# Two stages of an eight-stage kernel: the quantised FFN in one block, and expert choice with its first list ahead of the experts and the others among them

## The edit

In the quantised FFN, loads, norm, rounding, up-product and Gelu share one block; semaphores stand for the former block ends. The x maximum is taken of the untransposed rows, x is split by token group, the output weights' scales come behind the splits, GpSimd adds the output bias to X, hidden maxima are taken over four Gelu outputs at once, and the first token group of hidden is rounded tile by tile.

```diff
+            def _(pe):
+                pe_rows(pe, 0)
+                pe_weights(pe)
+                for g in range(1, NG):
+                    pe_rows(pe, g)
+                pe_weights_back(pe)
+                pe.wait_ge(w_int_ready, NC)
+                for g in range(NG):
+                    pe.wait_ge(x_ready, g + 1)
+                    for f in range(NF):
+                        pe_up(pe, g, f)
...
             @block.gpsimd
...
+                pool.wait_ge(b_loaded, 32)
+                pool.tensor_tensor(k.X[:], k.X[:], b_out[:].unsqueeze(1).broadcast_to([P, NT, D]),
+                                   ALU.add).then_inc(bias_added, 1)
+                pool.wait_ge(max_step, 2 * NG + 1)
+                pool.partition_all_reduce(sc[:, 6:7], sc[:, 5:6], P, bass.bass_isa.ReduceOp.max).then_inc(max_step, 1)
...
+                split(0)
+                split(1)
+                low(0)
+                split(2)
+                low(1)
+                split(3)
+                v.wait_ge(w_out_loaded, 16)
+                link(v.tensor_reduce(w_amax[:, 0, :], w_out[:], AX.X, ALU.max, apply_absolute_value=True))
...
+                low(2)
+                low(3)
+                for h in range(2 * NG):
+                    g, f0 = h // 2, h % 2 * HALF
+                    v.wait_ge(gelu_done, HALF * (h + 1))
+                    v.tensor_reduce(absmax[:, h:h + 1], hidden[:, f0:f0 + HALF, g * GN:(g + 1) * GN],
+                                    AX.XY, ALU.max, apply_absolute_value=True).then_inc(max_step, 1)
...
+                round_tile(0, 0)
+                for q in range(GT):
+                    if q + 1 < GT:
+                        round_tile(q + 1, 0)
+                    round_tile(q, 1)
```

```diff
+                for n in range(STEPS):
+                    link(v.tensor_scalar(mid[:], cuts[:, n, :], low(n), None, ALU.add))
+                    link(v.tensor_tensor(over[:], keyT[:].unsqueeze(1).broadcast_to([P, CUTS, P]),
+                                         mid[:].unsqueeze(2).broadcast_to([P, CUTS, P]), ALU.is_gt))
+                    with nc.allow_low_precision("counts up to 128 are exact in bf16"):
+                        v.tensor_reduce(part[:], over[:], AX.X, ALU.add).then_inc(compared, 1)
+                    meanwhile(n)
+                    v.wait_ge(counted, n + 1)
+
+                    link(v.tensor_scalar(held[:, n % 2, 0:CUTS], pc[:, 0:CUTS], float(TOP), step_width(n),
+                                         ALU.is_ge, ALU.mult))
+                    link(v.tensor_reduce(low(n + 1), held[:, n % 2, :], AX.X, ALU.add))
...
+                pe.wait_ge(ranks_ready, 3)
+                for j in range(2):
+                    pe.matmul(pp[:, j * P:(j + 1) * P], k.before[:], flag[:, j, :], start=True, stop=False)
+                    ins = pe.matmul(pp[:, j * P:(j + 1) * P], k.ones[:], ahead[:, j, :], start=False, stop=True)
+                ins.then_inc(ranked, 1)
+                pe_list(pe, pI, 0)
...
+                list_at_up = {0: 2, 2: 3, 4: 4, 6: 5}
+                list_at_down = {0: 6, 2: 7}
+                pe_list(pe, pI, 1)
+                pe_turn(pe, 0)
+                for e in range(E):
...
+                    for f in range(NF):
+                        if e == 0 and f in list_at_up:
+                            pe_list(pe, pI, list_at_up[f])
+                        pe_up(pe, e, f)
...
             @block.vector
             def _(v):
...
+                dve_hot(v, 1)
+                for e in range(2, E):
+                    dve_hot(v, e)
+                    dve_list(v, pI, e - 1)
+                dve_list(v, pI, E - 1)
                 for e in range(E):
                     for sb in range(SB):
```

More of the change, by code:

```diff
@@ new lines, in _, with act_rows @@
+            @block.tensor
+            def _(pe):
[9 more added lines that the diff above has]
+                        pe_up(pe, g, f)
+            def act_rows(act, g):
+                for c in range(NC):
+                    act.wait_ge(xn_turned, g * NC + c + 1)
+                    act.copy(XNT[:, c, g * GN:(g + 1) * GN], px[:, c, :]).then_inc(xn_copied, 1)
@@ L1854, in _ @@
                     act.copy(w_int[:, c, :], ptb[:, c, :]).then_inc(w_int_ready, 1)
                 act.wait_ge(minus_round, 1)
[L1857 to L1860, removed]
+                act_high(act, 0)
+                act_high(act, 1)
+                act.wait_ge(b_loaded, 32)
+                for n in range(NG * NF):
+                    g, f = n // NF, n % NF
+                    act.wait_ge(summed, n + 1)
+                    act.activation(hidden[:, f, g * GN:(g + 1) * GN], ps[:, n % 4, :], ACT.Gelu,
+                                   bias=b_in[:, f:f + 1], scale=sum_scale[:, f:f + 1]).then_inc(gelu_done, 1)
+                    if n in (3, 7):
+                        act_high(act, 2 + n // 4)
@@ L1906, in _, with split @@
                 link(v.tensor_scalar(sum_scale[:], w_amax[:, 2, :], sc[:, 4:5], None, ALU.mult))
-                for c in range(NC):
-                    link(v.tensor_scalar(xq[:, c, :], XNT[:, c, :], sc[:, 3:4], ROUND, ALU.mult, ALU.add))
-                    v.tensor_scalar(XNT[:, c, :], xq[:, c, :], 1.0 / 256.0, ROUND - ROUND / 256.0,
+                v.wait_ge(xn_copied, NG * NC)
+                def split(g):
+                    cols = slice(g * GN, (g + 1) * GN)
+                    link(v.tensor_scalar(xq[:, :, cols], XNT[:, :, cols], sc[:, 3:4], ROUND, ALU.mult, ALU.add))
+                    v.tensor_scalar(XNT[:, :, cols], xq[:, :, cols], 1.0 / 256.0, ROUND - ROUND / 256.0,
@@ L1916, in _ @@
                                            op0=ALU.subtract, op1=ALU.subtract).then_inc(x_ready, 1)
[L1919 to L1960, removed]
@@ L1993, in add_group, with round_tile @@
                         k.tile_stats(v, g * GT + q)
[L1995 to L1999, removed]
+                def round_tile(q, half):
+                    cols = slice(q * P, (q + 1) * P)
+                    if half == 0:
+                        v.tensor_scalar(hidden[:, :, cols], hidden[:, :, cols], sc[:, 8:9], ROUND,
+                                        ALU.mult, ALU.add).then_inc(rounded, 1)
+                    else:
+                        v.wait_ge(rounded, max(1, 2 * q))
+                        v.tensor_scalar(hq[:, 0, :, cols], hidden[:, :, cols], ROUND, sc[:, 9:10],
+                                        ALU.subtract, ALU.mult).then_inc(rounded, 1)
+                round_tile(0, 0)
+                for q in range(GT):
+                    if q + 1 < GT:
+                        round_tile(q + 1, 0)
+                    round_tile(q, 1)
                 for g in range(NG):
@@ L2960, in expert_choice_moe @@
         W2 = k.sbuf("e_W2", [P, 2, NF, D], FP32, es)
+        payload = k.sbuf("e_payload", [P, NT, E, PARTS], BF16, es)
+        slots = k.sbuf("e_slots", [P, P], FP16, es)
+        pos_lo = k.sbuf("e_pos_lo", [P, NT, E], FP16, es)
+        block_of = k.sbuf("e_block_of", [P, NT, E], FP32, es)
+        hot = k.sbuf("e_hot", [P, 2, NT, P], BF16, es)
+        paid = k.sbuf("e_paid", [P, 2, NT, SB, PARTS], BF16, es)
+        lists = k.sbuf("e_lists", [P, 2, SB, 2], FP32, es)
         w_in = [k.sem(f"e_w_in{j}") for j in range(2)]
@@ new lines, in expert_choice_moe, with dve_hot @@
+        hot_ready, listed, list_copied, list_kept = (k.sem("e_" + s) for s in (
+            "hot_ready", "listed", "list_copied", "list_kept"))
+        def dve_hot(v, e):
+            if e >= 2:
+                v.wait_ge(listed, e - 1)
+            for sb in range(SB):
+                v.scalar_tensor_tensor(out=paid[:, e % 2, :, sb, :],
+                                       in0=block_of[:, :, e].unsqueeze(2).broadcast_to([P, NT, PARTS]),
+                                       scalar=float(sb), in1=payload[:, :, e, :],
+                                       op0=ALU.is_equal, op1=ALU.mult).then_inc(hot_ready, 1)
+            v.tensor_tensor(hot[:, e % 2, :, :], slots[:].unsqueeze(1).broadcast_to([P, NT, P]),
+                            pos_lo[:, :, e].unsqueeze(2).broadcast_to([P, NT, P]), ALU.is_equal).then_inc(hot_ready, 1)
@@ new lines, in pe_list, with dve_list @@
+        def pe_list(pe, pI, e):
+            pe.wait_ge(hot_ready, (SB + 1) * (e + 1))
+            if e >= 1:
+                pe.wait_ge(list_kept, 2 * e)
+            out = pI[:, 0:SB * PARTS]
+            for t in range(NT):
+                ins = pe.matmul(out, hot[:, e % 2, t, :], paid[:, e % 2, t, :, :].rearrange("p s j -> p (s j)"),
+                                start=t == 0, stop=t == NT - 1)
+            ins.then_inc(listed, 1)
+        def dve_list(v, pI, e):
+            rows = pI[:, 0:SB * PARTS].rearrange("p (s j) -> p s j", j=PARTS)
+            v.wait_ge(listed, e + 1)
+            v.tensor_copy(lists[:, e % 2, :, :], rows[:, :, 0:2]).then_inc(list_copied, 1)
+            v.tensor_reduce(G[:, e, :], rows[:, :, 2:PARTS], AX.X, ALU.add).then_inc(list_kept, 1)
```

(162 more changed lines are left out.)

382 lines of the change are left out of this document (196 added, 186 removed).

## What the kernel has to compute

```python
def _L0_ffn_ref(x, W_in, b_in, W_out, b_out):          # d_ff = 1024
    W_in_sim = quantize_w8_per(W_in, axis=0)           # 127 / max |w| of each column, round, scale back
    W_out_sim = quantize_w8_per(W_out, axis=1)
    x_sim = quantize_a16(x)                            # 32767 / max |x| of the whole tensor
    hidden = jax.nn.gelu(x_sim @ W_in_sim + b_in, approximate=False)
    hidden_sim = quantize_a16(hidden)
    return hidden_sim @ W_out_sim + b_out

def _L3_ffn_ref(x, Wg, W1, b1, W2, b2):                # 8 experts, n = 2048, k = 512
    S = jax.nn.sigmoid(xt @ Wg).T
    G, I = jax.lax.top_k(S, k)                         # every expert takes its 512 best tokens
    ex = xt[I]
    hid = jax.nn.gelu(jnp.einsum('ekh,ehf->ekf', ex, W1) + b1[:, None, :], approximate=False)
    out = (jnp.einsum('ekf,efh->ekh', hid, W2) + b2[:, None, :]) * G[..., None]
    return jnp.zeros_like(xt).at[I.reshape(-1)].add(out.reshape(-1, h))

x = x + _L0_ffn_ref(_layernorm(x), ...)                # second of the eight stages
x = x + _L3_ffn_ref(_layernorm(x), ...)                # last
```

## The kernel as it stood

| what | us |
|---|---|
| time before, median of 3 runs (2089.01 to 2097.72) | 2091.37 |
| the profiled execution: time, span | 2095.39, 2093.7 |
| TensorE, VectorE, ScalarE, GpSimd busy | 1625.4, 1085.9, 686.1, 408.2 |
| quantised FFN: first load issued; last row statistics of the stage | 212.44; 362.79 |
| its x maximum starts; last of the 32 Gelu maxima starts; first rounding of hidden starts | 229.44; 297.46; 300.01 |
| expert choice: row statistics start; first search step starts; operation behind the search starts | 1713.39; 1750.41; 1799.48 |
| last operation on the lists starts; first gather starts; first expert product starts | 1838.80; 1840.33; 1850.11 |
| one list's products on TensorE | 0.60 |
| GpSimd product of 128x2048 f32, mean | 3.88 |

### Its profile

The page is one execution under the profiler, slowest core; times in us unless marked ns, Lnnn a source line. Parts: engine busy times, 40 slices in busy tenths (PEclk is TensorE's granted clock), DMA queues, the critical chain, the costliest instruction groups (busy, mean ns, idle before and its releaser), DMA issues. The chain is left out here.

```text
span 2093.7 us, 23999 instructions
## 1 busy us (share of the span) xinstructions
PE 1625.4 (78%) x8031; PEld 999.3 (48%) x8036; DVE 1085.9 (52%) x1968; ACT 686.1 (33%) x1177; POOL 408.2 (19%) x438
## 2 busy tenths in 40 slices
PE   4999279678886369999678899947996943079997
PEld 3998148642223336665434222444654533046665
DVE  5988674579993431111658788633213574811011
ACT  1111250327773542222243566533222220012221
POOL 3542300221000034210613000000000810023332
PEclk9999689878898579999878999989999975579999
DMA  3000100000001611111333220020001206014441
GB/s 103 1 2 1 43 0 7 17 1 1 1 1 51 227 44 45 45 45 33 107 110 116 82 62 17 1 56 0 0 0 35 86 5 181 0 31 113 117 121 20
DMA packets 97067, 101.12 MB, mean 48 GB/s; under 512 B 36976, under 2 KB 80816, under 8 KB 96720
## 3 DMA queue, kind: packets, MB, share of 16 engines
q1 hardware_dynamic: 85280, 78.84, 12.4%
q0 software_dynamic: 11696, 21.09, 4.4%
HBM read 77.58 MB, written 22.02 MB: 48 GB/s over the span
## 5 line engine op out<-in xcount | busy, mean ns | idle before, releaser
L933 DVE TENSOR_REDUCE m_m<-m_ring 128x1 f32<-128x512 f32 x256 | 158.6, 683 | 12.6 <-PE m_ring L794 10.6
L906 ACT ACTIVATE m_PT<-m_pst 128x1024 f32<-128x1024 f32 x128 | 127.9, 1023 | 95.8 <-PE m_pst L843 95.8
L1180 ACT ACTIVATE r_PT<-r_pst 128x512 f32<-128x512 f32 x256 | 136.1, 605 | 66.4 <-PE r_pst L1128 66.3
L1204 DVE TENSOR_REDUCE r_mx<-r_ring 128x2 f32<-128x1024 f32 x128 | 151.7, 1219 | 11.2 <-PE r_ring L1082 8.7
L3287 DVE TENSOR_TENSOR ee_y<-ee_py,e_b 128x256 f32<-128x256 f32 x32 | 13.6, 425 | 218.3 <-PE ee_py L3229 218.3
L2426 DVE TENSOR_TENSOR ce_av<-ce_gl,ce_pu 128x512 f32<-128x512 f32 x40 | 27.5, 688 | 183.1 <-ACT ce_gl L2394 183.1
L3219 PE MATMUL ee_ps<-ee_xgT,e_W 128*128 128x512 f32 x256 | 113.7, 603 | 0.9 <-ACT ee_xgT L3257 0.9
L3229 PE MATMUL ee_py<-e_W,ee_hid 128*128 128x256 f32 x512 | 112.6, 381 | 1.2 <-ACT ee_hid L3265 0.8
L2796 POOL COPY s_qT<-XNT 128x256 f32 x16 | 6.3, 397 | 509.3 <-DMA s_beta<-in_L_xattn_beta_dram 509.3
L794 PE MATMUL m_ring<-m_KA,m_QA 97*128 97x512 bf16 x256 | 87.3, 398 | 22.8 <-PEq L1369 11.9
L3229 PEld LDWEIGHTS ee_py<-e_W,ee_hid 128*128 128x128 f32 x512 | 96.6, 190 | 16.4 <-issue 1.8
(11 more groups left out here) (682 smaller groups left out, 3344.2 us busy)
## 6 DMA issues: line engine op xcount, KB each, us to landing
e_W<-in_L_ffn_W_dram SPq DMA_DIRECT2D x16, 1024.0 KB
c_results_by_slot<-ce_ys SPq DMA_DIRECT2D x40, 128.0 KB, 1.7
c_Wg<-in_L_ffn_Wg_dram SPq DMA_DIRECT2D x1, 4096.0 KB
c_Wu<-in_L_ffn_Wu_dram SPq DMA_DIRECT2D x1, 4096.0 KB
c_Wd<-in_L_ffn_Wd_dram SPq DMA_DIRECT2D x1, 4096.0 KB
s_mask<-in_mask_BxSxS_ik_dram SPq DMA_DIRECT2D x16, 256.0 KB, 2.6
m_q_rows<-m_pieces SPq DMA_DIRECT2D x24, 128.0 KB
m_k_rows<-m_pieces POOLq DMA_DIRECT2D x24, 128.0 KB, 3.5
```

Source lines behind the costliest of these rows:

```text
L906: act.activation(PT[:, p, j, :, :].rearrange("p a s -> p (a s)"), pst[:, n % 2, :], ACT.Exp, scale=0.25).then_inc(exp_done, 1)
L933: v.tensor_reduce(m[:, Q % 2, n % 4, n // 4:n // 4 + 1], bank(at), AX.X, ALU.max).then_inc(ring_free, 1)
L1180: act.activation(PT[:, kc, j, :], pst[:, n % 3, :], ACT.Exp, scale=0.25).then_inc(exp_done, 1)
L1204: v.tensor_reduce(mx[:, Q % 2, qt, 2 * pair:2 * pair + 2], ring[:, at % 2, :, :], AX.X, ALU.max).then_inc(place_free, 1)
```

## Measured

The edit saved 3.5% of the run time.

| | us |
|---|---|
| before, median of 4 runs (2089.01 to 2097.72) | 2094.14 |
| after, median of 4 runs (2018.42 to 2022.26) | 2020.88 |
| ratio after to before, 95% interval | 0.9651 [0.9624, 0.9677] |
| span of the profiled execution, before and after | 2093.7, 2020.4 |

The account below looks back on a forecast made before the run. Both edited stages were taken as serial, one engine working while the others wait, so what leaves their chains leaves the span. Quantised stage 26 us plus expert choice 47 us gave 73 us: 2018 us, range 2003 to 2036.

Parts of the forecast that it names:

- Quantised stage: Quantised FFN: earlier norm, up-product no longer waiting for GpSimd's rounding of output weights, down-product 2 to 3 us sooner; 26 us saved.
- Router interleaved with the norm: Expert choice: the router's 13.82 us of products, interleaved with the norm, end about 4 us sooner.
- Search: Expert choice: a search step falls from 3.29 to an estimated 2.1 us; 15 steps save 17 us.
- From the search to the first gather: Expert choice: one list instead of eight and ranks by product leave about 10 of 39.7 us; 30 us saved.
- Lists among the experts: Expert choice: the other seven lists cost TensorE 0.6 us each among the experts and some waiting; 4 to 5 us lost.
- Stalls of unrolled code: Unrolled programs: code loading stalls them, thirty stalls like one 3.06 us operation outweigh the gain; about 2108 us, chance of slower 0.02.

## Looking back

### Why the prediction was right

Main cause: both edited stages were chains in which one engine worked while the others waited, and what the change took out of these chains came out of the span. The time went from 2094.14 to 2020.88 us, 73 us less, of which the quantised FFN gave 27.5 and expert choice 44.7 by the traces; only 22.5 us of that can be work that VectorE no longer does. With expert choice changed alone the kernel took 2049.02 us against 2091.93, 43 us less, and its last stage was as long (335.3 us) as with both changes (335.6), so the two gains do not depend on each other.

- *Quantised stage, forecast 26 us; measured 27.5.* Two steps carried it: VectorE splits the first part of x sooner, and the up-product no longer stands behind GpSimd's rounding of the output weights. The up-product came 29.1 us earlier in its stage, 18.0 by the sooner split and 11.1 by the wait that is gone. It started at 239.60 us of the timeline where 237 was forecast, in an execution whose stage also began 2.3 us later. With the wait for the rounding put back into the changed kernel, and nothing else, it took 2039.28 us, 18.4 more. The Gelus ended at 269.7, forecast 270, which from the start of the stage is about 2.6 us sooner than forecast. GpSimd's bias addition ended at 269.85, forecast about 273; then 3.5 us were lost that were not foreseen, because the all-reduce did not follow when its input was ready. The sooner end of the Gelus made up for most of them. The down-product followed the first rounding 2.7 us sooner than before (2.14 us after it, before 4.80), as forecast.
- *Router interleaved with the norm, forecast 4 us; measured 4.9.* Nearly all of it is the 4.66 us wait for the router's weights, which the forecast had in part (3.7).
- *Search, forecast 17 us; measured 15.3.* A bare step takes 2.14 us, as estimated (2.1). What the term left out is what the ten operations cost that were moved into the steps, to run while TensorE answers. Eight of them make their step 2.21 to 2.22 us, the reciprocal of 0.94 us makes it 2.75, and one step took 2.58, in which VectorE waited 0.51 us for TensorE's answer: 1.6 us in all.
- *From the search to the first gather, forecast 30 us; measured 30.7.* 40.85 us became 10.17 (the forecast's 39.7 counted to the last operation on the lists). By the two timelines about half, 20.05 to 5.10 us, lies ahead of the selectors (VectorE's comparisons that mark which token goes where in a list): two prefix sums, and the payload, the token numbers and scores that the lists carry. The other half, 20.80 to 5.07, is seven of the eight lists. Building all lists ahead of the experts again took 21.6 us in front, as each list now has its own payload step and read-out, and gave 8.3 back later; the time was 2033.50 us, 12.6 more than with seven of them among the experts. The first half, the ranks by products and the payload under the search, was not tried alone.
- *Lists among the experts, forecast 4 to 5 us lost; measured 6.2.* This is the step that failed, in its mechanism, though its size came close: it was put down to TensorE's products for the lists, 0.6 us each, and some waiting that was not placed. The products take 0.39 to 0.47 us each among the expert's products, and the whole stretch from the first expert product to the end grew by only 1.7 us. The other 4.5 us lie ahead of it. One list's products are 0.6 of them; the rest is that, while VectorE built selectors, GpSimd's gathers of the first expert took 2.3 to 3.2 us in place of 1.0. With VectorE held back until three of them had landed they took 1.0 to 1.25, and the first product started 8.65 us behind the first gather in place of 14.26; the time, 2019.50 us, could not be told from 2020.88.
- *Stalls of unrolled code, the way to the other side (2108 us).* The edited stages show no stretch of such stalls: 15 unrolled search steps follow at 2.14 to 2.75 us, and the 128 unrolled up-products run at 0.43 us for two. The slow operation on which this way rested stands in a norm that was not edited, and takes 3.06 us there after the change as before it; no run shows what makes it slow.

That the sum met the measured time within 3 us is partly luck: the terms are off by 0.7 to 2 us each, some up and some down.

### What to carry to other kernels

Look for the stretches in which a timeline shows one engine at work, and ask of each block end which operation there nobody needs yet: here the rounding of weights needed only 40 us later stood in front of the up-product, and seven lists stood in front of an expert that needs one. Then look at what sets the start once that wait is gone: here it was VectorE's split, and shortening it gave 18.0 of the 29.1 us. Move work that a later consumer needs beside other work, then look at what it meets: the lists that went among the experts cost 1.7 us beside TensorE's products, and about 5 us where their selectors met GpSimd's gathers. A forecast by stretches, each from rows of its own stage, served here because the stages are serial.

### What the runs showed of the hardware

**VectorE's selectors and GpSimd's gathers.** An indirect gather takes 1.0 us on GpSimd alone (1.25 the first) and 2.3 to 3.2 us when it starts while VectorE runs a comparison with two operands in SBUF; it then ends 0.9 to 1.1 us after the comparison. One that was half done when a comparison began took 1.00. The Trainium skill, "SBUF — State Buffer", section "Who interferes with whom", says that such an instruction of VectorE contends with GpSimd's reads of SBUF, and infers that building a transfer's descriptors is not held up by it. These gathers are held up, and they read their row numbers from SBUF, so the first would account for these rows. Whether building descriptors is held up as well the rows cannot tell: no run here separates the reading from the descriptors.

**TensorE's clock in the router.** Windows over the router's products, the changed kernel and then the one with all lists ahead; the code in them is the same (columns: stretch, length, busy time with count for each engine, granted clock, DMA share, GB/s).

```profile
1694.00:1698.00 4.00, 3.52 (x16) 3.16 (x17) 4.00 (x14) 1.69 (x3) 0.00 (x0) 0.50 0.65 221
1698.00:1706.00 8.00, 8.00 (x41) 8.00 (x39) 0.30 (x1) 1.83 (x4) 0.00 (x0) 0.50 1.06 158
```

```profile
1694.00:1698.00 4.00, 3.49 (x18) 3.13 (x19) 4.00 (x14) 1.65 (x3) 0.00 (x0) 0.55 0.66 218
1698.00:1709.00 11.00, 10.73 (x81) 10.63 (x79) 0.57 (x3) 4.08 (x7) 0.00 (x0) 0.79 0.92 157
```

In the changed kernel TensorE was busy for all 8.00 us of the second window, and the granted clock was 0.50, the lower of the two levels (1.2 and 2.4 GHz), behind a stretch in which it had waited 8.62 us for the norm:

```profile
1694.48 3.82 PE L3161 MATMUL e_pt<-ident,e_XN 128*128 128x128 f32 x16 [8.62 <-DVE e_XN L3220]
```

In the other execution the clock rose after the same wait (8.62 us) and the same transposes, and 16 products took 1.85 us in place of 3.42; the last 32 took 5.64 in place of 6.83, so it fell again within them. From the row statistics to the scores it then took 23.9 us in place of 30.2. Which of the two an execution gets is worth 6.25 us here, as much as the smaller terms of this study; the kernel before had the lower level here too (0.50 over its router's products). Why the clock rises in one execution and not in the other no run shows.

**GpSimd's all-reduce.** In the changed kernel it started 5.80 us after the bias addition ended, though its input was ready after 2.3; with GpSimd idle for 24.65 us ahead of it (the up-product held back for the rounding), it started 0.14 us after its input. The kernel before has such a pause the other way round: the rounding of the output weights started 7.44 us after an all-reduce, though its scales were ready 6.5 us earlier (236.94, against 243.46), so this pause was part of what the up-product waited for there. The Trainium skill, "GPSIMD Engine Reference", section "2.1 Instruction dispatch", gives about 6 us for loading code at the first call of a freshly loaded GpSimd kernel; that would fit in size, but no row here shows a load, and the cause stays open.
